# Epsilon as a third entry of the variance aggregation, in place of an addition, in an eight-core attention and expert kernel

## The chip, the cores and the metric

The kernel runs as one program on the 8 cores of one Trainium2 chip. Each core has a matrix engine (TensorE, PE in the views, with its weight loads as PEld), a vector engine (VectorE, DVE), an activation engine (ScalarE, ACT), a general engine (GpSimd, POOL) and a queue for transfers (SyncE, SP). Each engine runs its own instructions strictly in the order in which they are written, and they meet only at semaphores. Nothing is exchanged between the cores: each does two of the sixteen batches and reads all weights.

The metric is the device time of one execution in microseconds (us), taken on the slowest core.

## The reference

`x` has shape (16, 128, 256) in float32, and the context has the same shape. What is computed, with the parts that don't matter here left out:

```
def layernorm(x, eps=1e-05):
    m = mean(x); v = var(x)                  # over the 256 features, v with divisor 256
    return (x - m) / sqrt(v + eps)

q = layernorm(x)
x = x + ctx . sigmoid(q^T ctx / sqrt(128))   # attention of one batch: 256 x 256 scores
h = layernorm(x)
combine = top 8 of 32 experts from softmax(h . gate_weight^T), thresholded and normalised
x = x + sum over experts: (silu(g) * u) . down^T * combine,  [g, u] = h . gate_up^T
```

So there are two normalisations, each with `v + eps` under the root. Those two places are what the change touches. The 32 experts have 96 hidden units each, 3072 in all, and every token is sent through all of them; the routing only weighs the results.

## The kernel before, in words

A core holds two batches of 128 tokens, so 256 tokens, and 256 features. Tokens of a batch lie on the 128 partitions.

**First norm and attention.** TensorE first multiplies zeros (L407), then adds `x` into the attention accumulator through an identity matrix (L314), turns the context (L307), forms the scores (L300) and applies them (L321), each for batch 0 and then batch 1. The scores need the query `q`, which is the normalised `x`. For each batch VectorE runs `bn_stats` over the 256 features (L535), `bn_aggr` on the result (L539), and an addition of epsilon to the variance (L543). GpSimd raises that to the power -1/2 (L725). VectorE then subtracts the mean and multiplies (L547).

**Second norm.** When TensorE has finished the attention of a batch, with `x` included, VectorE runs the same three steps from the accumulator, GpSimd the same power, and VectorE writes the normalised `xn` (L552). In VectorE's written order both batches' statistics stand ahead of the first `xn`; between the two `xn` stands a small subtraction for the routing weights (L532 on gw_s). Meanwhile TensorE multiplies zeros six times (L407 again), and then turns `xn` of batch 0 (L328), multiplies zeros once, turns `xn` of batch 1, multiplies zeros once, and starts the routing (L339) and the experts.

**Experts.** Twelve steps over the hidden units. A step has 24 matmuls for gate and up (L382) and, from the fifth step on, 12 for the down projection of the step four back (L396); the last four down projections stand behind them. Every float32 weight is split into a high and a low part: ScalarE casts the high part (L439), GpSimd subtracts for the low part of gate and up (L721), VectorE for that of down (L532). GpSimd's 24 subtractions stand directly behind the last of the four powers in its queue. After the last step VectorE adds the residual (L715) and the output is stored.

**What orders the work around the change.** The order is written by hand, engine by engine, with semaphores: `stats1_done`, `var1_done`, `ve1_done` and `rstd1_done` link the steps of the first norm, and the same with 2 those of the second. A `bn_aggr` waits for its own `bn_stats`, the addition of epsilon for its `bn_aggr`, GpSimd's power for the addition, and the normalisation for the power.

A result of `bn_stats` is six numbers for each partition: two entries of a count, a mean and a sum of squared deviations, one for each half of the features. `bn_aggr` combines entries into a mean and a variance.

Of the kernel before, what the change touches and what calls it, by code (L numbers as in the profile page):

```python
# [26 lines left out]
P = 128  # L27
# [39 lines left out]
def attention_ffn(nc, x_d, ctx_d, ctxt_d, gw_d, gu_d, down_d, alpha_d, out_d):  # L67
    with ExitStack() as ctx:
# [34 lines left out]
        stats1 = sb("stats1", [P, BPC, 6])  # L103
        mv1 = sb("mv1", [P, BPC, 2])
        ve1 = sb("ve1", [P, BPC])
        rstd1 = sb("rstd1", [P, BPC])
        stats2 = sb("stats2", [P, BPC, 6])
        mv2 = sb("mv2", [P, BPC, 2])
        ve2 = sb("ve2", [P, BPC])
# [42 lines left out]

        stats1_done = sem("stats1_done")
        var1_done = sem("var1_done")
        ve1_done = sem("ve1_done")
# [8 lines left out]
        ve2_done = sem("ve2_done")  # L164
# [363 lines left out]
        def _(dve):  # L528
# [5 lines left out]
            def statistics(b, x_b, stats, stats_done):  # L534
                nc.vector.bn_stats(stats[:, b, :], x_b).then_inc(stats_done, 1)  # L535

            def variance(b, stats, stats_done, mv, var_done):
                dve.wait_ge(stats_done, b + 1)
                nc.vector.bn_aggr(mv[:, b, :], stats[:, b, :]).then_inc(var_done, 1)  # L539

            def add_eps(b, mv, var_done, ve, ve_done):
                dve.wait_ge(var_done, b + 1)
                ts(ve[:, b:b + 1], mv[:, b, 1:2], LN_EPS, None, ALU.add).then_inc(ve_done, 1)  # L543
# [125 lines left out]
            nc.vector.memset(zeros[:], 0.0).then_inc(zeros_ready, 1)  # L669
            for b in range(BPC):  # L670
                dve.wait_ge(x_loaded[b], 16)
                statistics(b, x_sb[:, b, :], stats1, stats1_done)
                variance(b, stats1, stats1_done, mv1, var1_done)
                add_eps(b, mv1, var1_done, ve1, ve1_done)
# [4 lines left out]
            for b in range(BPC):  # L679
                dve.wait_ge(att_done, b + 1)  # L680
                statistics(b, att_ps(b), stats2, stats2_done)
                variance(b, stats2, stats2_done, mv2, var2_done)
                add_eps(b, mv2, var2_done, ve2, ve2_done)
# [35 lines left out]
        def _(pool):  # L719
# [3 lines left out]
            def inverse_std(b, ve, ve_done, rstd, rstd_done):  # L723
                pool.wait_ge(ve_done, b + 1)
                nc.gpsimd.tensor_tensor(rstd[:, b:b + 1], ve[:, b:b + 1], minus_half[:], ALU.pow).then_inc(rstd_done, 1)  # L725
# [18 lines left out]
            for b in range(BPC):  # L744
                inverse_std(b, ve1, ve1_done, rstd1, rstd1_done)
            for b in range(BPC):
                inverse_std(b, ve2, ve2_done, rstd2, rstd2_done)
# [40 lines left out]
```

## Time and profile before

| what | us |
|---|---|
| median of three runs | 76.98 |
| the three runs | 77.07, 76.98, 71.19 |
| the profiled execution's own time | 70.96 |
| span of its slowest core, core 7 | 69.2 |
| spans of all cores | 68.1 to 69.2 |

The page of the profile shows core 7. Its engines are busy as follows: TensorE 65.1 us (94% of the span), VectorE 47.2, ScalarE 39.1, GpSimd 39.3. The chain of work that ended last is 91% TensorE, 3% VectorE and 1% GpSimd.

How it is read: the chain of work goes back from the last instruction to whatever released each step. A timeline row gives the start, the duration, the engine, the line and the operands, and in brackets how long the engine had been idle and what ended that. The ends of matmuls are modelled. The span runs from the first to the last instruction of one core; the execution's own time is 1.76 us more than the span of core 7.

### The profile page before, as it was taken

What the parts mean: (1) busy time and instruction counts of PE and PEld (TensorE: products, weight loads), DVE (VectorE), ACT (ScalarE), POOL (GpSimd) and SP (SyncE); (2) the same over time, 40 slices, a digit from 0 to 9 for tenths busy, and PEclk for the clock granted to TensorE, in tenths of its full rate; (3) what the DMA queues carried; (4) which work ended last, traced back from release to release, by engine and by line L of the source; (5) the groups of instructions that cost most, each with busy time, mean ns of one, the idle gap of its engine ahead of it and who ended that gap; (6) DMA issues with size and microseconds to landing.
All of it is one profiled execution on the core that took longest, in us unless ns stands there. A gap on an engine that the chain in (4) does not pass through costs nothing.

```text
span 69.2 us, 1312 instructions; the slowest of 8 cores (68.1 to 69.2 us)
## 1 busy us (share of the span) xinstructions
PE 65.1 (94%) x484; PEld 60.1 (87%) x484; DVE 47.2 (68%) x102; ACT 39.1 (56%) x67; POOL 39.3 (57%) x38
## 2 busy tenths in 40 slices
PE   3999999999999999999999999999999999999940
PEld 1277883599999999999999999999999999999930
DVE  1084248721898997999999999969997594640040
ACT  3502690699999978995096979393561933210000
POOL 4033007999999999999999999998000000000000
PEclk9999999999999999999999999999999999999998
DMA  0827899899999999999304030000000000000012
GB/s 0 232 66 133 297 400 308 303 265 334 332 345 336 348 342 348 295 345 329 133 9 152 25 132 0 0 0 9 0 0 0 0 0 0 0 9 0 0 65 87
DMA packets 4758, 10.34 MB, mean 150 GB/s; under 512 B 784, under 2 KB 1552, under 8 KB 4752
## 3 DMA queue, kind: packets, MB, share of 16 engines
q1 hardware_dynamic: 4464, 10.00, 45.2%
q10 hardware_dynamic: 288, 0.26, 1.1%
q8 instruction: 4, 0.07, 0.4%
q14 instruction: 2, 0.02, 0.1%
HBM read 9.99 MB, written 0.26 MB: 148 GB/s over the span
## 4 chain that ended last, share of the span: by engine, by line
PE 91%; DVE 3%; POOL 1%; issue 1%
PE gu_ps L382 50%; PE out_ps L396 25%; PE out_ps L407 4%; PE gu_ps L300 3%; PE gu_ps L314 3%; PE gu_ps L321 3%; PE out_ps L339 1%; PE out_ps L307 1%; POOL rstd L725 1%; DVE xn L552 1%; DVE stats L535 1%; PE out_ps L328 1%; DVE y_sb L715 1%; PE out_ps L348 0%; DVE zeros L669 0%
## 5 line engine op out<-in xcount | busy, mean ns | idle before, releaser
L382 PE MATMUL gu_ps<-xnt_s,gu_s 128*128 128x256 f32 x288 | 36.4, 284 | 0.0
L382 PEld LDWEIGHTS gu_ps<-xnt_s,gu_s 128*128 128x128 f32 x288 | 35.2, 192 | 0.0
L721 POOL TENSOR_TENSOR gu_s<-gu_raw,gu_s 128x512 fp32r<-128x512 f32 x24 | 33.4, 1428 | 0.0
L396 PE MATMUL out_ps<-down_s,hid_s 128*128 128x256 f32 x144 | 18.6, 283 | 0.0
L396 PEld LDWEIGHTS out_ps<-down_s,hid_s 128*128 128x128 f32 x144 | 17.9, 192 | 0.0
L439 ACT CAST gu_s<-gu_raw 128x1024 fp32r<-128x1024 f32 (+1 forms) x13 | 12.6, 979 | 0.0
L532 DVE TENSOR_TENSOR down_s<-down_raw,down_s 128x512 fp32r<-128x512 f32 x12 | 11.8, 1008 | 0.0
L480 ACT CAST hid_s<-gu_ps 128x512 fp32r<-128x512 f32 x10 | 5.9, 587 | 7.5 <-DVE gu_ps L662 7.5
L470 ACT ACTIVATE gu_ps<-gu_ps 128x512 f32<-128x512 f32 x10 | 5.9, 590 | 5.2 <-PE gu_ps L382 5.2
L654 DVE TENSOR_TENSOR gate_w<-gu_ps,cw 128x512 f32<-128x512 f32 x10 | 6.8, 680 | 2.2 <-ACT gu_ps L470 2.2
L662 DVE TENSOR_TENSOR gu_ps<-gu_ps,gate_w 128x512 f32<-128x512 f32 x10 | 7.0, 698 | 1.0 <-PE gu_ps L382 0.8
L532 DVE TENSOR_TENSOR hid_s<-gu_ps,hid_s 128x512 fp32r<-128x512 f32 x10 | 6.8, 680 | 0.7 <-ACT hid_s L480 0.7
L445 ACT CAST down_s<-down_raw 128x512 fp32r<-128x512 f32 x12 | 7.1, 618 | 0.0
L725 POOL TENSOR_TENSOR rstd<-ve,minus_half 128x1 f32<-128x1 f32 x4 | 2.2, 550 | 8.2 <-DVE ve L543 8.1
L715 DVE TENSOR_TENSOR y_sb<-out_ps,x 128x256 f32<-128x256 f32 x2 | 0.8, 424 | 4.7 <-PE out_ps L396 4.7
L407 PE MATMUL out_ps<-zeros 128*128 128x512 bf16 x6 | 2.7, 630 | 1.2 <-DVE zeros L669 1.2
L532 DVE TENSOR_TENSOR hid_s<-hid,hid_s 128x512 fp32r<-128x512 f32 x2 | 2.9, 1457 | 0.5 <-ACT hid_s L480 0.5
L734 POOL TENSOR_TENSOR hid<-hid,cw 128x512 f32<-128x512 f32 x2 | 3.0, 1530 | 0.0
L407 PEld LDWEIGHTS out_ps<-zeros 128*128 128x128 bf16 x6 | 0.7, 137 | 2.3 <-DVE zeros L669 1.2
L300 PE MATMUL gu_ps<-ctx_sb,q 128*128 128x256 f32 x8 | 2.7, 469 | 0.0
L535 DVE BATCH_NORM_STATS2 stats<-x_sb 128x6 f32<-128x256 f32 x2 | 0.8, 422 | 2.4 <-DMA x_sb<-in_x 2.4
L455 ACT COPY ctxt_sb<-out_ps 128x256 f32<-128x256 f32 x1 | 0.4, 372 | 3.5 <-PE out_ps L307 3.5
(72 smaller groups left out, 42.4 us busy)
## 6 DMA issues: line engine op xcount, KB each, us to landing
gu_raw<-in_gu SPq DMA_DIRECT2D x11, 512.0 KB, 10.9
down_raw<-in_down SPq DMA_DIRECT2D x12, 256.0 KB, 10.8
gu_raw<-in_gu SPq DMA_DIRECT2D x2, 256.0 KB, 6.5
ctx_sb<-in_ctx SPq DMA_DIRECT2D x2, 128.0 KB, 3.9
x_sb<-in_x SPq DMA_DIRECT2D x1, 128.0 KB, 2.8
x_sb<-in_x ACTq DMA_DIRECT2D x1, 128.0 KB, 3.0
out<-y_sb SPq DMA_DIRECT2D x1, 128.0 KB, 2.0
out<-y_sb ACTq DMA_DIRECT2D x1, 128.0 KB, 1.8
```

Of the source, the lines that this page charges most:

```text
L300: nc.tensor.matmul(scores_ps(b, n), q[:, b, n * P:(n + 1) * P], ctx_sb[:, b, :], start=True, stop=True).then_inc(scores_done, 1)
L382: last = nc.tensor.matmul(out[:, tile * TOK:(tile + 1) * TOK], gu_weights(s, i, m, half, tile), xnt_s[:, j, m, :], start=(n == 0), stop=(n ...
L396: last = nc.tensor.matmul(out_ps[:, t, 0:H], hid_s[:, s % HID_S_SLOTS, i, at:at + P], down_part(s, j)[:, tile * H:(tile + 1) * H], start=( ...
L407: nc.tensor.matmul(out, zeros[:, 0:P], zeros[:], start=True, stop=True)
L439: nc.scalar.copy(gu_part(s, 0, half), gu_whole(s, half)).then_inc(gu_hi, 2 if half is None else 1)
L445: nc.scalar.copy(down_part(s, 0), down_whole(s)).then_inc(down_hi, 1)
L470: nc.scalar.activation(hid[:, s, :] if s < EARLY else gate_ps(s), gate_ps(s), ACT.Silu).then_inc(silu_done, 1)
L480: nc.scalar.copy(hid_s[:, s % HID_S_SLOTS, 0, :], hid_whole(s)).then_inc(hid_hi, 1)
L532: return tt(out, whole, hi.bitcast(F32), ALU.subtract)
L654: tt(gate_w[:, s % 2, :].rearrange("p (i t) -> p i t", i=PAIR), gate_ps(s).rearrange("p (i t) -> p i t", i=PAIR), cw[:].unsqueeze(1).to_br ...
L662: tt(up_ps(s), up_ps(s), gate_w[:, s % 2, :], ALU.mult).then_inc(gated_done, 1)
L721: return nc.gpsimd.tensor_tensor(out, whole, hi.bitcast(F32), ALU.subtract)
```

## The change

`stats1` and `stats2` become one tile `stats` with nine numbers for each norm and batch, in place of six. Two memsets on VectorE, ahead of all statistics, set the third entry: numbers 6 and 7 (count and mean) to 0 and number 8 (the sum of squares) to 256 epsilon. `bn_aggr` reads all nine. With the sum of squares larger by 256 epsilon and the count still 256, the variance comes out as `v + eps`. The addition `add_eps`, its tiles `ve1` and `ve2` and its semaphores are gone; GpSimd's power waits for `bn_aggr` and reads its variance in place.

```
-        stats1 = sb("stats1", [P, BPC, 6])
+        stats = sb("stats", [P, 2, BPC, 9])
         mv1 = sb("mv1", [P, BPC, 2])
-        ve1 = sb("ve1", [P, BPC])
         rstd1 = sb("rstd1", [P, BPC])
-        stats2 = sb("stats2", [P, BPC, 6])
         mv2 = sb("mv2", [P, BPC, 2])
-        ve2 = sb("ve2", [P, BPC])
...
-            def statistics(b, x_b, stats, stats_done):
-                nc.vector.bn_stats(stats[:, b, :], x_b).then_inc(stats_done, 1)
+            def statistics(b, x_b, norm, stats_done):
+                nc.vector.bn_stats(stats[:, norm, b, 0:6], x_b).then_inc(stats_done, 1)
...
                 dve.wait_ge(stats_done, b + 1)
-                nc.vector.bn_aggr(mv[:, b, :], stats[:, b, :]).then_inc(var_done, 1)
-
-            def add_eps(b, mv, var_done, ve, ve_done):
-                dve.wait_ge(var_done, b + 1)
-                ts(ve[:, b:b + 1], mv[:, b, 1:2], LN_EPS, None, ALU.add).then_inc(ve_done, 1)
+                nc.vector.bn_aggr(mv[:, b, :], stats[:, norm, b, :]).then_inc(var_done, 1)
...
             nc.vector.memset(zeros[:], 0.0).then_inc(zeros_ready, 1)
+            nc.vector.memset(stats[:, :, :, 6:8], 0.0).then_inc(eps_ready, 1)
+            nc.vector.memset(stats[:, :, :, 8:9], H * LN_EPS).then_inc(eps_ready, 1)
+            dve.wait_ge(eps_ready, 2)
             for b in range(BPC):
                 dve.wait_ge(x_loaded[b], 16)
-                statistics(b, x_sb[:, b, :], stats1, stats1_done)
-                variance(b, stats1, stats1_done, mv1, var1_done)
-                add_eps(b, mv1, var1_done, ve1, ve1_done)
+                statistics(b, x_sb[:, b, :], 0, stats1_done)
+                variance(b, 0, stats1_done, mv1, var1_done)
...
-                statistics(b, att_ps(b), stats2, stats2_done)
-                variance(b, stats2, stats2_done, mv2, var2_done)
-                add_eps(b, mv2, var2_done, ve2, ve2_done)
+                statistics(b, att_ps(b), 1, stats2_done)
+                variance(b, 1, stats2_done, mv2, var2_done)
...
-            def inverse_std(b, ve, ve_done, rstd, rstd_done):
-                pool.wait_ge(ve_done, b + 1)
-                nc.gpsimd.tensor_tensor(rstd[:, b:b + 1], ve[:, b:b + 1], minus_half[:], ALU.pow).then_inc(rstd_done, 1)
+            def inverse_std(b, mv, var_done, rstd, rstd_done):
+
+                pool.wait_ge(var_done, b + 1)
+                nc.gpsimd.tensor_tensor(rstd[:, b:b + 1], mv[:, b, 1:2], minus_half[:], ALU.pow).then_inc(rstd_done, 1)
```

VectorE's queue at the start of the program and through the first norm (`zeros` is the tile that TensorE multiplies, `mv` mean and variance, `ve` variance plus epsilon), before:

```order
L669 MEMSET zeros 128x256
L535 BN_STATS stats<-x_sb 128x6 [waits x_loaded0]
L539 BN_AGGR mv<-stats 128x2 [waits stats1_done]
L543 TENSOR_SCALAR ve<-mv 128x1 [waits var1_done]
L535 BN_STATS stats<-x_sb 128x6 [waits x_loaded1]
```

and with the change:

```order
L662 MEMSET zeros 128x256
L663 MEMSET stats 128x4x2
L664 MEMSET stats 128x4
L531 BN_STATS stats<-x_sb 128x6 [waits x_loaded0,eps_ready]
L536 BN_AGGR mv<-stats 128x2 [waits stats1_done]
L531 BN_STATS stats<-x_sb 128x6 [waits x_loaded1]
```

Two memsets now stand between that of `zeros` and the first statistics, which also waits for them, and the addition is gone from between the batches.

VectorE's queue in the second norm (`gu_ps` is the attention accumulator, `rstd2_done` comes from GpSimd, `att_done` from TensorE), before:

```order
L535 BN_STATS stats<-gu_ps 128x6 [waits att_done]
L539 BN_AGGR mv<-stats 128x2 [waits stats2_done]
L543 TENSOR_SCALAR ve<-mv 128x1 [waits var2_done]
L535 BN_STATS stats<-gu_ps 128x6 [waits att_done]
L539 BN_AGGR mv<-stats 128x2 [waits stats2_done]
L543 TENSOR_SCALAR ve<-mv 128x1 [waits var2_done]
L552 TENSOR_SCALAR xn<-gu_ps,mv,rstd 128x256 [waits rstd2_done]
L532 TENSOR_TENSOR gw_s<-gw_sb,gw_s 128x2x32 [waits gw_hi]
L552 TENSOR_SCALAR xn<-gu_ps,mv,rstd 128x256 [waits rstd2_done]
```

and with the change:

```order
L531 BN_STATS stats<-gu_ps 128x6 [waits att_done]
L536 BN_AGGR mv<-stats 128x2 [waits stats2_done]
L531 BN_STATS stats<-gu_ps 128x6 [waits att_done]
L536 BN_AGGR mv<-stats 128x2 [waits stats2_done]
L545 TENSOR_SCALAR xn<-gu_ps,mv,rstd 128x256 [waits rstd2_done]
L528 TENSOR_TENSOR gw_s<-gw_sb,gw_s 128x2x32 [waits gw_hi]
L545 TENSOR_SCALAR xn<-gu_ps,mv,rstd 128x256 [waits rstd2_done]
```

One instruction and one wait are gone behind each aggregation; nothing else changed its place.

GpSimd's queue from the end of its preparations to its first subtraction, before:

```order
L741 AFFINE_SELECT ident<-ident 128x128
L725 TENSOR_TENSOR rstd<-ve,minus_half 128x1 [waits ve1_done,consts_ready]
L725 TENSOR_TENSOR rstd<-ve,minus_half 128x1 [waits ve1_done]
L725 TENSOR_TENSOR rstd<-ve,minus_half 128x1 [waits ve2_done] x2
L721 TENSOR_TENSOR gu_s<-gu_raw,gu_s 128x512 [waits gu_hi] x10
```

and with the change:

```order
L736 AFFINE_SELECT ident<-ident 128x128
L720 TENSOR_TENSOR rstd<-mv,minus_half 128x1 [waits var1_done,consts_ready]
L720 TENSOR_TENSOR rstd<-mv,minus_half 128x1 [waits var1_done]
L720 TENSOR_TENSOR rstd<-mv,minus_half 128x1 [waits var2_done] x2
L715 TENSOR_TENSOR gu_s<-gu_raw,gu_s 128x512 [waits gu_hi] x10
```

The same instructions in the same places; the four powers wait for the aggregation and read `mv`.

## Rows read from the trace of the kernel before

**Rows 1.** Spans and mean granted TensorE clock of all cores.

```profile
core 1: 68.1 us, clock 1.000
...
core 7: 69.2 us, clock 0.996
```

**Rows 2.** Chain that ended last, core 7: start us, us, what.

```profile
10.42 0.02 issue
10.44 0.44 DVE stats L535
...
10.91 0.19 DVE mv L539
11.10 0.02 issue
11.12 0.16 DVE ve L543
11.29 0.07 issue
11.36 0.56 POOL rstd L725
...
11.94 0.55 DVE xn L552
...
12.54 0.44 PE out_ps L328 x2
12.97 0.22 PE gu_ps L407
...
13.24 0.60 PE out_ps L339 x4
```

**Rows 3.** The same chain on core 1.

```profile
9.35 0.44 DVE stats L535
...
12.14 0.60 PE out_ps L339 x4
```

**Rows 4.** Waits of TensorE, core 7: us in total, times, longest.

```profile
PE out_ps L407 <- DVE zeros L669: 1.2, 1, 1.2
```

**Rows 5.** Groups of VectorE by line, core 7, to 13 us (busy us, mean ns).

```profile
L539 DVE BATCH_NORM_AGGREGATE mv<-stats 128x2 f32<-128x6 f32 x4 | 0.7, 182 | 0.1
L543 DVE TENSOR_SCALAR ve<-mv 128x1 f32<-128x1 f32 x4 | 0.6, 154 | 0.1
...
L669 DVE MEMSET zeros<- 128x256 uint32 x1 | 0.3, 272 | 0.9 <-PEq L781 0.9
```

**Rows 6.** Timeline of VectorE, core 6, at the first statistics.

```profile
2.91 0.43 DVE L535 BATCH_NORM_STATS2 stats<-x_sb 128x6 f32<-128x256 f32 x1 [1.78 <-DMA x_sb<-in_x]
```

**Rows 7.** Timeline of core 2 at the first scores.

```profile
5.32 0.41 DVE L547 TENSOR_SCALAR q<-x_sb,mv,rstd 128x256 f32<-128x256 f32 x1
...
5.81 0.73 PEld L300 LDWEIGHTS gu_ps<-ctx_sb,q 128*128 128x128 f32 x4
```

**Rows 8.** Timeline of VectorE, core 7, both norms.

```profile
4.24 0.15 DVE L543 TENSOR_SCALAR ve<-mv 128x1 f32<-128x1 f32 x1
4.31 0.42 DVE L535 BATCH_NORM_STATS2 stats<-x_sb 128x6 f32<-128x256 f32 x1
...
10.04 0.18 DVE L539 BATCH_NORM_AGGREGATE mv<-stats 128x2 f32<-128x6 f32 x1
10.26 0.15 DVE L543 TENSOR_SCALAR ve<-mv 128x1 f32<-128x1 f32 x1
...
11.20 0.54 DVE L552 TENSOR_SCALAR xn<-gu_ps,mv,rstd 128x256 f32<-128x256 f32 x1
...
11.65 0.21 DVE L532 TENSOR_TENSOR gw_s<-gw_sb,gw_s 128x64 fp32r<-128x64 f32 x1
```

**Rows 9.** Timeline of TensorE and GpSimd, core 7, second norm.

```profile
10.24 1.46 PE L407 MATMUL gu_ps<-zeros 128*128 128x512 bf16 x6
...
11.87 2.52 POOL L721 TENSOR_TENSOR gu_s<-gu_raw,gu_s 128x512 fp32r<-128x512 f32 x2
```

More of the change, by code:

```diff
@@ L150, in attention_ffn @@
         consts_ready = sem("consts_ready")
+        eps_ready = sem("eps_ready")
         stats1_done = sem("stats1_done")
         var1_done = sem("var1_done")
-        ve1_done = sem("ve1_done")
         rstd1_done = sem("rstd1_done")
@@ L163, in attention_ffn @@
         var2_done = sem("var2_done")
-        ve2_done = sem("ve2_done")
         rstd2_done = sem("rstd2_done")
@@ L532, in lo_part, with variance @@
                 return tt(out, whole, hi.bitcast(F32), ALU.subtract)
-            def statistics(b, x_b, stats, stats_done):
-                nc.vector.bn_stats(stats[:, b, :], x_b).then_inc(stats_done, 1)
-            def variance(b, stats, stats_done, mv, var_done):
+            def statistics(b, x_b, norm, stats_done):
+                nc.vector.bn_stats(stats[:, norm, b, 0:6], x_b).then_inc(stats_done, 1)
+            def variance(b, norm, stats_done, mv, var_done):
                 dve.wait_ge(stats_done, b + 1)
-                nc.vector.bn_aggr(mv[:, b, :], stats[:, b, :]).then_inc(var_done, 1)
-            def add_eps(b, mv, var_done, ve, ve_done):
-                dve.wait_ge(var_done, b + 1)
-                ts(ve[:, b:b + 1], mv[:, b, 1:2], LN_EPS, None, ALU.add).then_inc(ve_done, 1)
+                nc.vector.bn_aggr(mv[:, b, :], stats[:, norm, b, :]).then_inc(var_done, 1)
             def queries(b):
@@ L744, in _ @@
             for b in range(BPC):
-                inverse_std(b, ve1, ve1_done, rstd1, rstd1_done)
+                inverse_std(b, mv1, var1_done, rstd1, rstd1_done)
             for b in range(BPC):
-                inverse_std(b, ve2, ve2_done, rstd2, rstd2_done)
+                inverse_std(b, mv2, var2_done, rstd2, rstd2_done)
             for s, half in POOL_GU:
```

## The prediction

> **What bounds the kernel now.** I read the spans of all cores first, then the chain of work on the slowest core and on the fastest, then TensorE's waits, and last the timelines around the two norms.
>
> The spans run from 68.1 us on core 1 to 69.2 on core 7 [rows 1]. What differs is only how late the attention is done: the statistics of the second batch in the second norm start at 10.44 us on core 7 and at 9.35 on core 1 [rows 2, 3]. From there on the cores are alike: 69.2 - 10.44 = 58.76 us are left on core 7, and 68.1 - 9.35 = 58.75 on core 1. So the kernel falls into three: up to the end of the attention, a chain of small steps to the first routing matmul (13.24 - 10.44 = 2.80 us on core 7, 12.14 - 9.35 = 2.79 on core 1), and the rest.
>
> In the rest TensorE is the bound. Its list of waits on other engines has a single row, that for the zeros at the start [rows 4]; through twelve steps it never waits for weights. The middle piece is the other way round: it is a chain through VectorE, GpSimd, VectorE and TensorE, with a whole addition of epsilon in it [rows 2]. This piece is on the path of every core, so a microsecond saved there is one saved at the end, if what follows moves with it.
>
> **The change, part by part.**
>
> *The two memsets.* They stand in VectorE's queue between the memset of zeros and the first statistics. What covers them is the wait for `x`: VectorE idles 1.78 us there on core 6, the least of the eight, and over 2 us on most [rows 6]. No row has a memset as small as these. Below, each costs nothing; above, each costs as much as that of 256 elements, 272 ns [rows 5], so both with a wait behind them some 0.6 us. That is a third of the cover, so I take nothing on the path. If `x` came within 0.6 us of the zeros, the rest of the 0.6 would delay the first `q`, and the next part says what that is worth. TensorE's start waits only for the zeros, whose memset still stands first.
>
> *The addition in the first norm, for both batches.* It makes each `q` earlier by about 0.18 us (worked out below). TensorE isn't waiting for `q`. The tightest core is core 2: `q` of batch 0 is written by 5.32 + 0.41 = 5.73 us, and the weights of the scores are loaded at 5.81, in their turn behind the context's turning [rows 7]. An earlier `q` finds TensorE still busy with what stands ahead. Worth: nothing.
>
> *The addition in the second norm, batch 0.* It runs from 10.26 to 10.41 us, and batch 1's statistics start at 10.44 [rows 8]. That looks as if the one released the other, but two readings speak against it. In the first norm, where the data lay ready, the next statistics started 0.07 us after the addition's start (4.24 and 4.31), so here they could have started at 10.33. And the chain puts the end of the attention's last matmul at 10.42 and the statistics 0.02 behind it [rows 2]. So TensorE sets 10.44, and without the addition VectorE will idle there from 10.22. Worth: nothing.
>
> *The addition in the second norm, batch 1.* Here it stands alone on the path. The chain has 0.19 us for the aggregation, 0.02 to the addition, 0.16 for it, 0.07 to GpSimd's power [rows 2]. The change leaves the aggregation, the 0.07 and the power; 0.02 + 0.16 = **0.18 us** go. GpSimd is free for it: the first power followed the addition that ended at 10.41 [rows 8], by the same 0.07 and 0.56, so it was through at 11.04, and will be some 0.18 sooner.
>
> The Trainium skill (VectorE: DVE Perf Modes, the section on the TRN2 errata) prices an SBUF operation of VectorE at 58 cycles plus its elements, at 0.96 GHz: for one element an estimate of 61 ns, which would make this part 0.06 + 0.02 = 0.08 us and the time 70.90. The same section says that the fixed part measured nearer 150 cycles, 156 ns; the trace's 154 ns [rows 5] agrees with that and not with the formula, and the row decides.
>
> *The longer aggregation.* It reads nine numbers in place of six. No row shows that. It can't be cheaper for reading more, so the lower end is nothing. The upper end is in proportion, 182 ns x 9/6 = 273, so 0.09 us more. Most of the 182 is there for one number already: the addition takes 154 [rows 5]. Five more numbers thus cost at most 28 ns, 5.6 each, and three more 17 ns. The row of the aggregation itself is the nearest, so I take **0.02 us**. Batch 0's hides in the idle time named above.
>
> *What is queued behind.* `xn` of batch 0 started 0.08 us after the second addition's start, at 11.20 [rows 8]. Now it follows the aggregation; at the earliest 0.08 after its start, 10.99, at the latest behind its end, about 11.12. The routing subtraction then starts 0.45 later and takes 0.21 [rows 8], so VectorE is free by 11.78 at the latest. `xn` of batch 1 was at 11.94 and is due at 11.94 - 0.16 = 11.78. It just fits. TensorE's zero multiplications end by 11.70 [rows 9]; even if `xn` of batch 0 were turned only then, the two turns of 0.44 us and the single multiplication of 0.22 would be through at 12.36 [rows 2], and batch 1's turn is due at 12.54 - 0.16 = 12.38. So nothing there takes the saving back; what is late next is still the second power.
>
> *The rest.* GpSimd's subtractions follow its last power directly, at 11.87 [rows 9], and ScalarE's casts of the weights stand in its queue behind those of the turned `xn`. Both move with the norm, so the supply of split weights starts as much earlier as TensorE does. The two powers that read `mv` in place of `ve` read one number a partition as before: nothing.
>
> Sum: 0.18 - 0.02 = 0.16 us. The profiled execution took 70.96 us (its span of 69.2 and 1.76 around it), which gives **70.8 us**.
>
> How that stands to the runs shown: 71.19 is near the profiled execution, 76.98 and 77.07 are 6 us above both, and the median is one of these. The trace holds no such execution, so no row tells where the 6 us are. I make the forecast against the profiled one. A time of the upper kind would be 76.98 - 0.16 = 76.8.
>
> **The rivals.**
>
> *Batch 0's addition counts too.* If statistics of batch 1 were held by VectorE and not by TensorE, they would start up to 10.44 - 10.25 = 0.19 us sooner (the aggregation's end at 10.22 and 0.03), and the time were 70.8 - 0.19 = 70.6. For it: the addition's end fits to 0.03 us. Against: the two readings above. The Trainium skill (VectorE: DVE Perf Modes, the section "The DRAIN you can't avoid") says that the next operation does not start until the pipeline is empty, by which each addition would hold its successor to its end; the pair at 4.24 and 4.31 [rows 8] does not show that. Chance 5%.
>
> *The saving is given back.* The experts start earlier but then wait for weights or a subtraction of GpSimd, and the time is 70.96 as before. For it: GpSimd takes 2.52 us for two halves [rows 9] and a step of TensorE wants two, so it isn't far ahead. Against: it starts earlier by the same 0.16, and TensorE has no such wait now [rows 4]. Chance 7%.
>
> *The aggregation is dear, and the kernel slower.* An entry with count 0 or an odd number of entries could take another way through VectorE. Place: the aggregation of batch 1. It decides from 0.18 us on: at twice its 182 ns the saving is eaten (70.96), at three times the time is 70.96 - 0.18 + 0.36 = 71.1, slower than before. For a loss of 2% (1.4 us) it would need 1.6 us more, nearly nine times. For it: no row has such an entry. Against: 28 ns for five numbers. Chance 5%.
>
> That the variance doesn't come out as meant would change the output, not the time, since no duration here hangs on the values.
>
> **How the numbers follow.** Forecast, near the profiled execution: 53%, in 70.6 to 71.3 us (the 70.8 with the 0.23 that lies between 70.96 and 71.19 below it and twice that above). The same saving in a time of the upper kind: 30%, at 76.6 to 77.1. The three rivals: 5, 7 and 5%. The likeliest is 70.8. Its own range with the rivals and the bounds of the aggregation (0 to 0.09) is 70.4 to 71.4. That holds 70%, so the range must reach to the other kind: **70.4 to 77.1**. In between I expect nothing.
>
> Against an execution of its own kind every case lies within 0.6%, far below the 2% that a measurement of this kernel can tell from no change. Over 2% it comes out only if times of different kinds are set against each other, or by what no row shows: **faster 6%, within 2% 90%, slower 4%**.
>
> **What would show each step.** The aggregation at about 0.20 us; the power starting 0.07 to 0.09 us behind the aggregation's end; a new idle time of about 0.2 us of VectorE before batch 1's statistics in the second norm, ended by TensorE; from those statistics to the first routing matmul 2.64 us in place of 2.80, on every core; 58.6 us from them to the end in place of 58.76; the two memsets in VectorE's idle time before 2.9 us; no new wait of TensorE in the experts. The prediction is wrong if the 2.64 stays at 2.80, if the 58.6 doesn't follow it, or if the attention's end itself moves with the first norm.

## The result and the profile after

| | median us | executions |
|---|---|---|
| before | 76.89 | 77.07, 76.98, 71.19, 71.65, 76.80, 77.08 |
| changed | 76.64 | 76.63, 76.98, 76.23, 76.61, 76.68, 76.66 |

The ratio is 1.073, with a 95% interval from 1.064 to 1.082: the changed kernel counts as slower. The medians say the opposite, by a quarter of a microsecond. Both come from the same list. Two of the six executions of the kernel before, those of 71.19 and 71.65 us, are by their times such in which every core kept TensorE's full granted clock; in none of the six of the changed kernel did all cores keep it. The ratio leaves out executions above the fastest kind that a kernel showed, so it sets 71.4 against 76.6.

In the profiled execution of the changed kernel the clock is low on all eight cores, in the one shown of before [rows 1] on none. The spans and mean granted clocks of two of its cores, the slowest and the fastest:

```profile
core 2: 74.7 us, clock 0.840
...
core 4: 74.0 us, clock 0.839
```

From its page, the busy times and the granted clock in 40 slices of the span (a 9 stands for full speed):

```profile
PE 70.7 (95%) x484; PEld 66.2 (89%) x484; DVE 45.8 (61%) x100; ACT 39.3 (53%) x67; POOL 38.5 (52%) x38
...
PEclk9999998888888888888888888888888888888888
```

The same clock by stretches, core 2. The columns are the stretch, its length, the busy time and number of instructions of PE, PEld, DVE, ACT and POOL, then the granted clock, the DMA share and GB/s:

```profile
8.00:10.00 2.00, 2.00 (x11) 1.67 (x10) 0.63 (x2) 1.87 (x5) 0.03 (x1) 1.00 0.82 279
10.00:12.00 2.00, 1.98 (x10) 0.68 (x7) 1.72 (x5) 0.24 (x1) 1.68 (x3) 0.89 1.03 320
12.00:14.00 2.00, 1.98 (x12) 1.59 (x13) 0.85 (x2) 1.59 (x4) 1.92 (x3) 0.81 1.06 321
40.00:50.00 10.00, 10.00 (x77) 10.00 (x76) 6.88 (x9) 5.26 (x9) 7.55 (x6) 0.81 0.05 19
```

and the last stretch in the kernel before, core 7:

```profile
40.00:50.00 10.00, 10.00 (x86) 10.00 (x84) 9.39 (x13) 6.28 (x12) 8.23 (x6) 1.00 0.05 17
```

The clock is 1.00 (2.4 GHz) to about 10 us, falls to 0.81, between its two levels of 1.2 and 2.4 GHz, and stays there. TensorE is busy throughout in both, but gets through 77 matmul records in place of 86. Two steps of the experts in the chain of core 2 (start, us, what):

```profile
31.93 3.20 PE gu_ps L378 x24
35.13 1.60 PE out_ps L392 x12
```

and the same in the chain of before, core 7:

```profile
29.04 1.44 PE out_ps L396 x12
30.48 2.88 PE gu_ps L382 x24
```

Twelve steps times (0.32 + 0.16) are 5.8 us, and that is the whole distance from the 68.8 us of a usual core to 74.6. It is what I could not place before: the "time of the upper kind" is this.

The memsets and the steps of the second norm look as forecast. VectorE's timeline on core 2 (start, us, engine, line, operands; in brackets how long it idled before and what ended that), with one row of GpSimd and one of TensorE:

```profile
1.09 0.07 DVE L663 MEMSET stats<- 128x8 f32 x1
1.10 0.06 DVE L664 MEMSET stats<- 128x4 f32 x1
...
9.70 0.20 DVE L536 BATCH_NORM_AGGREGATE mv<-stats 128x2 f32<-128x9 f32 x1
10.10 0.43 DVE L531 BATCH_NORM_STATS2 stats<-gu_ps 128x6 f32<-128x256 f32 x1 [0.20 <-PE gu_ps L317]
10.56 0.20 DVE L536 BATCH_NORM_AGGREGATE mv<-stats 128x2 f32<-128x9 f32 x1
...
10.84 0.55 POOL L720 TENSOR_TENSOR rstd<-mv,minus_half 128x1 f32<-128x1 f32 x1 [0.32 <-DVE mv L536]
...
12.73 0.70 PE L335 MATMUL out_ps<-gw_s,xnt_s 128*128 128x64 f32 x4
```

The memsets are short and lie in the idle time before `x`. Batch 1's statistics, which stood right behind the addition in [rows 8], now come after 0.20 us of idle time that TensorE ends. The power starts 0.08 us behind the aggregation. From the statistics to the routing it is 2.63 us, part of it at the lower clock.

So the first question is whether the change brings the clock down, or whether that was the luck of the draw.

### The profile page after: what moved, and what is told of

It reads as the page before. It is cut to its first block, busy times and chain, and to the rows that moved or that the text cites. A ratio compares the mean times of both kernels' runs of the same rounds, so it can differ in the third digit from the quotient of the medians.

```text
span 74.7 us, 1311 instructions; the slowest of 8 cores (74.0 to 74.7 us)
## 1 busy us (share of the span) xinstructions
PE 70.7 (95%) x484; PEld 66.2 (89%) x484; DVE 45.8 (61%) x100; ACT 39.3 (53%) x67; POOL 38.5 (52%) x38
## 4 chain that ended last, share of the span: by engine, by line
PE 95%; DVE 1%; issue 0%
PE gu_ps L378 52%; PE out_ps L392 26%; PE out_ps L403 4%; PE gu_ps L296 3%; PE gu_ps L403 3%; PE gu_ps L317 2%; PE gu_ps L310 2%; PE out_ps L335 1%; PE out_ps L324 1%; PE out_ps L303 1%; DVE y_sb L709 1%; DVE zeros L662 0%; PE out_ps L344 0%
## 5 line engine op out<-in xcount | busy, mean ns | idle before, releaser
L378 PE MATMUL gu_ps<-xnt_s,gu_s 128*128 128x256 f32 x288 | 40.4, 305 | 0.0
L378 PEld LDWEIGHTS gu_ps<-xnt_s,gu_s 128*128 128x128 f32 x288 | 39.3, 220 | 0.0
L392 PE MATMUL out_ps<-down_s,hid_s 128*128 128x256 f32 x144 | 20.6, 304 | 0.0
L392 PEld LDWEIGHTS out_ps<-down_s,hid_s 128*128 128x128 f32 x144 | 19.9, 220 | 0.0
L528 DVE TENSOR_TENSOR down_s<-down_raw,down_s 128x512 fp32r<-128x512 f32 x12 | 11.1, 943 | 0.0
L528 DVE TENSOR_TENSOR hid_s<-gu_ps,hid_s 128x512 fp32r<-128x512 f32 x10 | 6.8, 680 | 0.7 <-ACT hid_s L476 0.7
L720 POOL TENSOR_TENSOR rstd<-mv,minus_half 128x1 f32<-128x1 f32 x4 | 2.2, 550 | 7.7 <-DVE mv L536 7.7
L528 DVE TENSOR_TENSOR hid_s<-hid,hid_s 128x512 fp32r<-128x512 f32 x2 | 2.6, 1279 | 0.8 <-ACT hid_s L476 0.8
L729 POOL TENSOR_TENSOR hid<-hid,cw 128x512 f32<-128x512 f32 x2 | 2.5, 1287 | 0.5 <-ACT cw L507 0.5
L403 PE MATMUL gu_ps<-zeros 128*128 128x512 bf16 x8 | 2.4, 404 | 0.0
```

The costliest lines, as they stand in the source:

```text
L378: last = nc.tensor.matmul(out[:, tile * TOK:(tile + 1) * TOK], gu_weights(s, i, m, half, tile), xnt_s[:, j, m, :], start=(n == 0), stop=(n ...
L392: last = nc.tensor.matmul(out_ps[:, t, 0:H], hid_s[:, s % HID_S_SLOTS, i, at:at + P], down_part(s, j)[:, tile * H:(tile + 1) * H], start=( ...
L403: nc.tensor.matmul(out, zeros[:, 0:P], zeros[:], start=True, stop=True)
L528: return tt(out, whole, hi.bitcast(F32), ALU.subtract)
```

## The experiments

Two theories. **Draw:** the fall of the clock comes with some executions of either kernel, and the change saves some 0.16 us in both kinds. **Cause:** the changed kernel, by its third entry or its shorter chain, brings the fall more often. The variants split the change in two: one keeps the third entry and the long chain, one has the short chain without the entry. A core is called fallen when its mean granted clock lies under 0.9. In the table "fallen" counts executions with such a core, and "long core" those in which a core that had not fallen took over 72 us (the mean clock of such cores is 0.95 to 0.98, of which one traced case comes below); a dash means that no ratio was formed.

| run | median us (n) | ratio to before, 95% | fallen | long core |
|---|---|---|---|---|
| e1_after_again | 73.93 (12) | 1.001 (0.996 to 1.006) | 5 | 1 |
| e1_before_again | 71.21 (12) | 1.001 (0.998 to 1.004) | 2 | 1 |
| e1_no_eps | 70.99 (13) | 0.998 (0.996 to 1.001) | 1 | 3 |
| e1_add_kept | 71.16 (12) | 1.002 (1.000 to 1.005) | 3 | 0 |
| before, beside these | 71.17 (35) | | 7 | 1 |
| e2_after_b | 71.43 (7) | 1.000 (0.994 to 1.006) | 2 | 0 |
| e2_after_c | 76.66 (6) | 1.077 (1.074 to 1.080) | 4 | 2 |
| e2_after_d | 74.34 (8) | 0.998 (0.995 to 1.001) | 3 | 1 |
| e2_norm2_x8 | 74.94 (6) | 1.027 (1.021 to 1.034) | 0 | 4 |
| before, beside these | 71.22 (11) | | 5 | 0 |
| e3_after_e | 71.07 (12) | 0.998 (0.995 to 1.001) | 1 | 2 |
| e3_after_f | 71.04 (12) | 0.999 (0.996 to 1.003) | 1 | 1 |
| e3_add_kept_b | 71.00 (12) | 0.999 (0.996 to 1.001) | 4 | 0 |
| e3_no_eps_b | 70.93 (12) | 0.996 (0.993 to 1.000) | 1 | 2 |
| before, beside these | 71.23 (35) | | 10 | 0 |
| e4_pool_waits | 76.62 (8) | - | 6 | 0 |
| e4_pool_waits_b | 76.46 (6) | - | 4 | 0 |
| e4_both | 76.18 (13) | 0.998 (0.994 to 1.001) | 7 | 0 |
| e4_both_b | 76.66 (14) | 0.997 (0.994 to 1.001) | 10 | 0 |
| before, beside these | 76.62 (23) | | 13 | 0 |

### Copies of the two kernels

No edit. Six copies of the changed kernel and one of the kernel before.

> The changed kernel, unaltered, in five more rounds. Theory A (chance): whether a core's granted TensorE clock falls from 1.00 to 0.81 at about 10.5 us has nothing to do with the change; some of the five executions should have all eight cores at about 1.00 and a time near 70.8 us, at the rate of the kernel before (2 of its 6 executions were near 71), so 0 to 3 of five, the others 76.2 to 77.0. Theory B (the change brings the clock down): none of the five under 76 us, while the kernel before shows one or two. In both, on every core the stretch from the second batch's statistics in the second norm to the first routing matmul is 2.63 us, not 2.80.

> The kernel before, unaltered, beside itself in five rounds: the rate at which its executions keep the full clock on all cores. Theory A: the same rate as for the changed kernel in this job, one or two of five near 71.0 and the rest 76.7 to 77.1, ratio to itself anywhere from 0.92 to 1.08 by which executions fell low. Theory B: clearly more executions near 71 than the changed kernel has.

> The changed kernel again, first of three copies that are to give some 36 executions beside as many of the kernel before, to settle how often the granted clock falls to 0.81 on a pair of cores. In the last job this was seen in 5 of 12 executions of the changed kernel and in 9 of 47 of the kernel before (its copy included). Theory A (chance): over the three copies together the share is that of the kernel before in this same job, within what some 36 executions can tell: at a fifth, 3 to 12 of 36. Theory B (the change brings the clock down): about 15 of 36 or more, while the kernel before stays at a fifth or below. Full-clock executions: median 0.20 us under the kernel before.

> Second of the three copies of the changed kernel: as for the first.

> Third of the three copies of the changed kernel: as for the first.

> The changed kernel once more, to go on counting. So far, on the chip of the last two jobs, the granted clock fell to 0.81 on some pair of cores in 14 of 33 executions of it and in 14 of 58 of the kernel before. Theory A (chance): here its share is that of the kernel before in this job, and the pooled shares draw together, to about 30% each. Theory B (the change raises the share): it stays near 40% or above here, the kernel before near 24% or below. In executions with the full clock on all cores: 70.8, 0.2 us under the kernel before.

> A second copy of the changed kernel, for the same count: as for the first, in both theories.

Measured: five copies of the changed kernel come out at ratios of 0.998 to 1.001; one shows 1.077, by the same accident as the result: six executions, none with every core at full clock and of usual length. Over the three jobs the clock fell in 16 of 57 executions of the changed kernel (28%) and in 24 of 93 of the kernel before (26%). The difference of 2 points is uncertain by 15. It always fell on whole pairs of cores (0 and 1, 2 and 3, ...), and how often depends on the job more than on the kernel: 7 of 35 for the kernel before in one, 13 of 23 in another, 4 of 6 in the result itself, by their times.

In the profile of the result's execution the clock falls at 10.23 to 10.87 us on the eight cores. What TensorE does earlier because of the change is the turning of `xn` and, on cores where they wait for `q`, the first scores. On cores 2 and 7 the scores weren't earlier: `q` was ready 0.43 and 0.50 us before their weights were loaded, and the change gives it 0.18. There the weights for the first turning are loaded at 11.23 and 10.97 us, when the clock had fallen, at 10.87 and 10.80. In the profile of e2_after_c the same holds on cores 2 and 5: the clock falls at 10.44 and 10.62 us, the weights for the turning are loaded at 10.96 and 10.90. What a core's own TensorE did differently can't have brought the clock down on these four. On the other eight fallen cores of the two profiles the scores may have been earlier, and the order of times excludes nothing. So the case rests on the counts above.

The saving is seen in an execution in which no core fell. The chain of core 4 in e1_after_again:

```profile
10.51 0.44 DVE stats L531
...
11.25 0.56 POOL rstd L720
...
11.84 0.55 DVE xn L545
...
13.10 0.60 PE out_ps L335 x4
```

From the statistics to the power 0.74 us in place of 11.36 - 10.44 = 0.92 [rows 2], and to the routing 2.59 in place of 2.80. On 43 of the 44 traced cores of the changed kernel that had not fallen this stretch is 2.59 us. This core's span is 69.0, so 55.9 us are left, as on core 7 before (69.2 - 13.24 = 55.96). And the groups of VectorE in the same profile (busy us, mean ns of one):

```profile
L536 DVE BATCH_NORM_AGGREGATE mv<-stats 128x2 f32<-128x9 f32 x4 | 0.8, 196 | 0.1
...
L663 DVE MEMSET stats<- 128x8 f32 x1 | 0.1, 65 | 0.0
L664 DVE MEMSET stats<- 128x4 f32 x1 | 0.1, 62 | 0.0
```

The third entry costs 196 - 182 = 14 ns.

The first norm turns out to lie on the path of some cores. The chain of core 4 in e1_before_again, the kernel before:

```profile
4.65 0.15 DVE ve L543
...
5.39 0.15 DVE ve L543
...
5.55 0.42 DVE q L547
...
6.01 1.13 PE gu_ps L300 x4
```

Both additions of the first norm stand in it, and TensorE's first scores follow `q` 0.04 us later. On 11 of the 32 traced cores with the long chain TensorE waits for `q` there, 0.06 to 0.81 us; on the eight cores of the profile shown of before, on none. From the first statistics to the first `q` it is 1.58 us with the addition and 1.40 with the change, so on such cores the end of the attention can move as well. None of the 11 was the slowest core of its execution. For the mean of all cores an estimate is 0.06 us, the 0.18 on 11 of 32.

### The third entry without the shorter chain

```
             def add_zero(b, mv, var_done, ve, ve_done):
                 dve.wait_ge(var_done, b + 1)
-                ts(ve[:, b:b + 1], mv[:, b, 1:2], LN_EPS, None, ALU.add).then_inc(ve_done, 1)
+                ts(ve[:, b:b + 1], mv[:, b, 1:2], 0.0, None, ALU.add).then_inc(ve_done, 1)
...
-                nc.vector.bn_aggr(mv[:, b, :], stats[:, b, :]).then_inc(var_done, 1)
+                nc.vector.bn_aggr(mv[:, b, :], stats[:, norm, b, :]).then_inc(var_done, 1)
```

with the memsets and the nine numbers of the changed kernel; the addition stays between aggregation and power, and adds zero.

> The changed kernel with an addition of zero put back between aggregation and power: third entry and memsets stay, the chain is as long as before and 0.02 us more. Theory A: 2.82 us from the second statistics to the first routing matmul; times near 71.0 or near 76.8 to 77.0 at the rate of the others. Theory B by way of the shorter chain: some executions near 71, as with the kernel before. Theory B by way of the third entry or the memsets: none under 76 us.

> The changed kernel with an addition of zero in the chain, again: third entry and memsets without the shorter chain. Theory A: the same share of fallen clocks as all others in this job. Theory B by way of the memsets and the third entry: the share of the changed kernel, near 40%. Theory B by way of the shorter chain: the share of the kernel before. Full-clock executions near 71.1.

Measured: ratios of 1.002 and 0.999. The chain of core 0 in e1_add_kept:

```profile
10.03 0.44 DVE stats L535
...
10.96 0.56 POOL rstd L730
...
12.84 0.60 PE out_ps L339 x4
```

0.93 us to the power and 2.81 to the routing: the chain of before, with 0.01 for the entry. The fall came in 7 of 24.

### The shorter chain without the third entry

The additions and their semaphores go, and nothing takes their place: epsilon is left out of the computation.

```
-                add_eps(b, mv1, var1_done, ve1, ve1_done)
...
-                pool.wait_ge(ve_done, b + 1)
+                pool.wait_ge(var_done, b + 1)
```

> The kernel before with the addition taken out and nothing in its place: six numbers for each aggregation, no memsets, epsilon left out of the computation. This is the shorter chain alone. Theory A: aggregation 0.182 us, 2.62 us from the second statistics to the first routing matmul (2.80 - 0.18); times in the same two groups, near 70.8 or near 76.6, at the rate of the others. Theory B by way of the shorter chain: no execution under 76 us, as with the change. Theory B by way of the third entry or the memsets: as many near 70.8 us as the kernel before has near 71.

> The kernel before without the addition and without epsilon, again: the shorter chain without memsets and third entry. It had 1 of 13 executions with a fallen clock. Theory A: the same share as all others here. Theory B by way of the shorter chain: near 40%. Theory B by way of the memsets and the third entry: the share of the kernel before. Full-clock executions near 70.8, as fast as the changed kernel's.

Measured: 0.998 and 0.996. The chain of core 0 in e1_no_eps, and the aggregation's group:

```profile
10.10 0.44 DVE stats L531
...
10.82 0.56 POOL rstd L715
...
12.68 0.60 PE out_ps L335 x4
```

```profile
L535 DVE BATCH_NORM_AGGREGATE mv<-stats 128x2 f32<-128x6 f32 x4 | 0.7, 182 | 0.1
```

0.72 us and 2.58. The fall came in 2 of 25. With the entry (changed kernel and add_kept) it came in 23 of 81, without it (before and no_eps) in 26 of 118; with the short chain in 18 of 82, with the long one in 31 of 117. Neither half of the change stands out; **cause** has no support left.

What the halves are worth is best read core by core, since each execution has eight. The mean span of the cores that had not fallen, those over 69.5 us left out: before 68.74 us (674 cores), add_kept 68.77 (172), changed 68.58 (391), no_eps 68.54 (187). So taking the addition away gives 0.19 us with the entry (add_kept to changed) and 0.20 without it (before to no_eps), and from before to changed 0.16 to 0.17 stays. The entry's 0.03 to 0.04 is not clear of the scatter of these means.

The traces show that this isn't the chain alone. On the traced cores of at most 69.5 us that had not fallen (16 of the kernel before, 41 of the changed one) the means are:

| stretch, us | before | changed | uncertainty of the difference (95%) |
|---|---|---|---|
| start to batch 1's statistics of the second norm | 9.96 | 9.85 | 0.25 |
| from there to the routing | 2.80 | 2.59 | under 0.01 |
| from the routing to the end | 55.99 | 56.16 | 0.09 |

So the chain gives 0.21 us on these cores, and some 0.17 of it is given back behind the routing. What is saved at the end so comes, it seems, in part from ahead of the statistics, as on the cores that wait for `q`, though the 0.11 there isn't clear of its own scatter.

### The chain made longer

Behind batch 1's addition eight more of zero, each waiting for the one ahead, and the power waits for the last.

```
+            def longer(b, ve):
+                for n in range(EXTRA):
+                    dve.wait_ge(ve2_done if n == 0 else extra_done, b + 1 if n == 0 else n)
+                    ts(ve[:, b:b + 1], ve[:, b:b + 1], 0.0, None, ALU.add).then_inc(extra_done, 1)
...
+            longer(BPC - 1, ve2)
             normalize(0)
```

> The kernel before with eight more additions of zero, one behind the other, between the second batch's addition of epsilon and its power in the second norm: the removed step, eight times over and with the sign turned. If a step there is on the path at its full length, as the prediction has it, the stretch from the second statistics to the first routing matmul grows from 2.80 by 8 x 0.18 = 1.44 us to 4.24 and the full-clock time from 71.0 to 72.4, a ratio of 1.020. Rival (the saving is given back by the experts' supply): the stretch grows but the time stays under 71.5. The share of executions with a fallen clock tells as well: if a shorter chain brings the clock down, this one should have fewer than the kernel before.

Measured: ratio 1.027, a median core span of 70.5 us in place of 68.8. The chain of core 1 from the first of the eight:

```profile
10.06 0.17 DVE ve L550
...
11.37 0.17 DVE ve L550
...
11.67 0.56 POOL rstd L735
```

and its stretches (columns as above):

```profile
10.00:11.00 1.00, 0.45 (x3) 0.00 (x0) 0.79 (x7) 0.00 (x0) 0.00 (x0) 1.00 0.92 315
11.00:12.00 1.00, 0.00 (x0) 0.00 (x0) 0.93 (x5) 0.00 (x0) 0.33 (x1) 1.00 1.03 377
...
15.00:16.00 1.00, 1.00 (x7) 1.00 (x7) 0.00 (x0) 0.98 (x2) 1.00 (x2) 0.50 1.12 358
```

Eight steps add 1.5 us to the chain, 0.19 each, and they come out at the end: a delay in this chain is a delay of the whole. That a saving in it is passed on as fully doesn't follow, and the table above shows that it isn't. Something is added on three of the eight profiled cores. TensorE idles 1.59 us on every core, but on these three its granted clock then stands at 0.50 (1.2 GHz), on core 1 from about 14.2 to 17.6 us. They took 70.9, 71.2 and 71.6 us, the other five 69.8 to 70.8. In the executions without a profile seven cores took 72.9 to 75.2 us at a mean clock of about 0.95, lower than the 0.976 of these three; what happened on them no trace shows.

### What the shorter chain loses

The table's last column holds a second finding. A core that had not fallen took over 72 us in 12 of 82 executions with the short chain, and in 2 of 117 with the long one; by cores, 13 of 610 against 2 of 866. (The kernel with eight more additions is in neither count; all its cores are longer.) Chance alone gives so uneven a split about once in a thousand, though the bound of 72 us was set with these times in view. One such core is in a profile: core 6 of e3_no_eps_b, span 76.4. Its timeline around the weighing of the first hidden units (DVE L528 on down_s is the first subtraction for the down weights):

```profile
23.15 8.65 DVE L528 TENSOR_TENSOR down_s<-down_raw,down_s 128x512 fp32r<-128x512 f32 x1
...
23.72 2.61 POOL L724 TENSOR_TENSOR hid<-hid,cw 128x512 f32<-128x512 f32 x2
...
26.23 5.02 POOL L711 TENSOR_TENSOR gu_s<-gu_raw,gu_s 128x512 fp32r<-128x512 f32 x4
31.72 0.68 DVE L646 TENSOR_TENSOR gate_w<-gu_ps,cw 128x512 f32<-128x512 f32 x1
...
33.87 1.41 PE L392 MATMUL out_ps<-down_s,hid_s 128*128 128x256 f32 x5 [5.54 <-DVE hid_s L528]
```

and the same place on core 1, span 68.5, in the same execution:

```profile
23.14 1.17 DVE L528 TENSOR_TENSOR down_s<-down_raw,down_s 128x512 fp32r<-128x512 f32 x1
...
23.72 3.01 POOL L724 TENSOR_TENSOR hid<-hid,cw 128x512 f32<-128x512 f32 x2
```

The instruction is the same, and it starts at the same point. On core 1 it ends after 1.17 us, and GpSimd's two instructions take 3.01. On core 6 GpSimd goes through its work without a break, in 2.61, and VectorE's instruction ends only at 31.80, when GpSimd has stopped at 31.25 for want of a new cast. TensorE then waits 5.54 us. Within the wait, at 32.1 us, its granted clock falls to 0.50, and it stays there to 38.9. These ten microseconds have 33 matmul records, the next ten 86 (columns as above):

```profile
30.00:40.00 10.00, 6.13 (x33) 6.16 (x34) 9.87 (x12) 5.01 (x8) 6.47 (x6) 0.66 0.37 115
40.00:50.00 10.00, 10.00 (x86) 10.00 (x85) 9.04 (x14) 7.74 (x12) 7.26 (x6) 1.00 0.15 53
```

So the 7.9 us by which core 6 is longer than core 1 are the wait of 5.54 and 2.4 more, of which the slower work at the low clock is a part. The mean clock of the other long cores, 0.95 to 0.98, fits such a pause, but none of them is traced. The Trainium skill (SBUF — State Buffer, the section "Who interferes with whom") says that a VectorE instruction with two inputs in SBUF and a GpSimd instruction that reads SBUF exclude each other, and that the later one is blocked until the other has ended. The trace agrees that it is blocked; but here it is blocked through seven GpSimd instructions, 8.65 us, and not through one of 1.3. What decides between core 1 and core 6 no row shows, nor why the shorter chain draws it more often.

A second loss is smaller, and its chain is traced. The chain of core 0 in e3_no_eps_b, span 69.9:

```profile
4.00 9.60 DMA gu_raw<-in_gu
...
13.68 1.06 ACT gu_s L435
...
14.81 8.78 POOL gu_s L711 x7
23.59 0.41 PE out_ps L344 x2
```

The second block of gate and up weights lands at 13.6 us. ScalarE's cast of it, due once `xn` of batch 1 has been turned, waits 1.32 us, GpSimd's subtractions follow late, and TensorE waits 1.4 us. In e2_after_b core 4 waits in the same way for the third block; from its list of waits (us, times, longest):

```profile
ACT gu_s L435 <- DMA gu_raw<-in_gu: 2.9, 2, 1.7
...
PEld out_ps L344 <- POOL gu_s L715: 1.9, 1, 1.9
```

Of the traced cores that had not fallen, 12 of 60 with the short chain have such a wait for one of these blocks, of 0.07 to 1.72 us, and 1 of 32 with the long one, of 0.23; chance alone gives this about once in thirty. The third block lands at about the same time with either chain (median 13.1 us with the short one, 12.9 with the long one). That a cast which is due 0.2 us sooner therefore finds it missing more often fits these numbers; no run shows it alone. On one more core, core 6 of e2_after_d, the first block landed so late that ScalarE's cast of it held up the norm: 3.87 us from the statistics to the routing in place of 2.59, then the clock at 0.50 from 14.6 to 18.0 us, and a span of 70.6.

Four runs tried to take both losses away. First GpSimd waits, ahead of the weighing, until the first down subtraction is done:

```
                     pool.wait_ge(cw_done, 1)
+                    pool.wait_ge(down_lo, 1)
                     for d in range(EARLY):
```

> The changed kernel with one more wait on GpSimd: its first weighing waits until VectorE's first subtraction for the down weights is done. So far 12 of 82 executions of the two kernels with the shorter chain had a core of more than 72 us at the full clock, against 2 of 117 of the two with the longer one; the one such core in a trace had exactly that subtraction standing for 8.65 us behind GpSimd's unbroken run. Theory C (it is that place): with the wait no core at the full clock is over 72 us here, where at the old share one or two of 12 executions would have one; GpSimd's weighing starts some 0.6 us later, and the time of the other executions stays at 70.9 (GpSimd isn't far ahead: at most 71.3). Rival D (it is another place, or chance has made the counts): such cores come at the old share. Both: the share of executions with a pair at 0.81 stays near a quarter.

> A second copy of the changed kernel with GpSimd's first weighing behind VectorE's first subtraction for the down weights, to go on counting: as for the first, in all theories. With the two others of this job some 48 executions have that wait, where the old share would give 7 with a core over 72 us at the full clock; theory C expects none, rival D five to nine.

Then, with that, the load of one number for every partition is moved from ahead of the second block to behind the third:

```
-            sp.dma_start(alpha[:], alpha_d.to_broadcast((P, 1))).then_inc(alpha_loaded, 16)
             for s in range(1, STEPS):
                 load_gu(s)
+                if s == 2:
+                    sp.dma_start(alpha[:], alpha_d.to_broadcast((P, 1))).then_inc(alpha_loaded, 16)
```

> As before it, and the load of alpha (128 packets of 4 bytes, wanted only at 17 us) issued behind the third step's weights instead of ahead of the second's. Theory E (on 12 of 60 cores with the shorter chain ScalarE's casts waited for weights that landed later than they were wanted, on 1 of 32 with the longer chain): with fewer packets ahead the third block lands 0.3 to 0.8 us sooner than its median of 13.1, the waits of ScalarE at the second to fourth cast fall to at most 1 of 8 cores, and cores of 69.5 to 71 us at the full clock become rarer; the median of full-clock executions 70.8. Rival F (alpha's packets cost the others nothing): landing at 13.0 to 13.1, waits on one core in five as now.

> A second copy of the kernel with both edits, for eight more traced cores and some 12 more executions: as for the first, in theories C to F.

Measured: of the 250 cores that had not fallen none took over 72 us (the longest 71.1). At 13 of 610 some five were due, but the kernel before had none of 138 beside them either, and in 27 of 41 executions the clock fell, which leaves few of the others. One core in a fallen pair took 77.1 us beside a partner at 74.6 (the execution of 78.89). So the wait may help, and isn't proven to. With the load moved, the third block lands at about 12.2 us and none of 16 traced cores waits for it; with the GpSimd wait alone it lands at 12.7 and 1 of 16 waits. The ten executions of e4_both and e4_both_b without a fallen core have a median of 70.76 us, the ten of the kernel before beside them 71.03, but the ratios (0.998 and 0.997) reach to 1.001. A kernel that beats both is not established.

## Why the prediction came out as it did

**The chain of the second norm held.** The aggregation takes 0.196 us (0.20 forecast); the power follows it by 0.07 to 0.08 us; VectorE idles 0.20 us before batch 1's statistics, ended by TensorE, so batch 0's addition cost nothing; the memsets take 65 and 62 ns before 1.2 us. The rivals of a dear aggregation and of batch 0 counting too are out. Where the forecast had 0.16 us less up to the routing, it is 0.20 to 0.21: the entry costs 14 ns where I rounded up to 20, and 0.04 more is gained between `xn` and the routing.

**"The rest" failed as a step.** I said that the supply starts as much earlier as TensorE does, so no new wait. ScalarE's and GpSimd's instructions do start earlier, but the weights they work on arrive when they arrive. I had looked at waits of TensorE alone [rows 4]; the slack that mattered lay one engine further back, between the landing of the third block and ScalarE's cast, and among the traced cores of the kernel before it was as little as 0.11 us. From the statistics to the end the forecast was 58.6 us in place of 58.76, and the prediction calls itself wrong if that doesn't follow. In the means above it is 58.75 in place of 58.78: what the chain gained is mostly given back. I gave "the saving is given back" 7% and had GpSimd's pace as its reason; a wait for the transfer is traced on a fifth of the cores. The stall of some 8 us behind GpSimd was in none of my cases.

**The first norm's "nothing" held in the one profile that I had, and not beyond it.** TensorE waits for `q` on 11 of 32 traced cores, and there the end of the attention can move with the first norm, which the prediction names as another sign of being wrong.

**That the size at the end is near is partly luck.** On the cores of at most 69.5 us that had not fallen 0.165 us stays, for 0.16 forecast, and 0.17 in the medians of the executions without a fallen core up to 71.5 us (70.86 against 71.03). But the chain gave more than forecast, the rest took some of it back, and the first norm may have added some. Without these bounds nothing is left: the cores that had not fallen take 68.78 us in the mean against 68.79, and the executions without a fallen core have medians of 71.10 (41) against 71.08 (69), and means of 72.29 against 71.39. The long cores are in this: 7 of 57 executions of the changed kernel have one, and 2 of 93 before. Some 7 us each, that is 0.86 us in the mean against 0.15, more than the change gains, if the counts hold.

**The step on the two kinds of time failed, and with it the verdict.** I couldn't place the 6 us between them, left them out of the sum, and wrote that over 2% comes out only if times of different kinds are set against each other, with 4% for slower. That is what happened: two executions of 71.4 against the changed kernel's 76.6, a ratio of 1.073. What the runs show in the place of the unplaced 6 us is a granted clock of 0.81 on pairs of cores, worth 5.8 us, that comes to either kernel in about a quarter of the executions, and in some jobs in far more. Two of the three runs shown had been of the upper kind, so that six more might all be of it was far likelier than 4% (at 4 in 6 each, as in the result's own runs of before, it is 9%), and I gave that kind 30% for the time while leaving its effect on the verdict nearly out. The time of 76.64 us is that case, where I had 76.8.

**Open:** what brings the clock down in some executions and not in others (the counts show no difference between the kernels, and one of 15 points could hide in them); why the short chain draws the stall more often, if it does; and how much of what is given back behind the routing is waiting for transfers.

## What to carry to other kernels

Taking an operation of one element for each partition out of a chain that stands alone on the path shortened that chain by 0.18 us here, the duration and the hand-over of a 154 ns addition, for 14 ns in the instruction ahead. Before counting such a saving as whole, look at the slack of everything that feeds what comes next, the landings of transfers too: work that starts earlier needs its data earlier. Look at more than one execution for a wait that one profile doesn't show. And look at the list of executions and at each core's clock before reading a ratio; six executions of either kernel can fall on either side of a gap of 5.8 us that neither has caused.

## What the runs showed of the hardware

- The granted clock of TensorE falls to 0.81 at 10 to 11 us, on pairs of cores, and stays there; a step of the experts then takes 11% longer (3.20 for 2.88 us). The Trainium skill (TensorE: Matmul & The Clock Gate, the section "Seeing it yourself") describes a limiter that takes a whole die to 13/16 of the clock once three of its cores run dense matmuls. The 0.81 agrees. That it takes a whole die does not: in one execution of the result cores 0, 1, 4 and 5 had it at 74.6 to 75.1 us, and cores 2, 3, 6 and 7 ran at 1.00 in 68.5 to 68.8.
- With 1.59 us without a matmul on every core, the granted clock went to 0.50 behind it on three of eight cores, for 3.4 us, and stayed at 1.00 on the other five. In and behind a wait of 5.54 us (core 6 of e3_no_eps_b) it stood at 0.50 for 6.8 us.
- One VectorE instruction of two SBUF inputs stood for 8.65 us while GpSimd worked without a break; beside the same work on another core it took 1.17.
- Aggregating nine numbers in place of six costs 14 ns, with a count of zero in the third entry; a memset of 4 or 8 elements takes 62 and 65 ns, far below the 272 of the one with 256 that had served as its upper bound.
